# The causal mask of the second attention's scores: written into the bank by ScalarE instead of a TensorE product

## What was changed

In `score_b` the product of an identity with the mask, which opened each bank, is dropped. ScalarE copies an f32 mask into the bank (`prime`), all 512 columns in slots 0 to 3 and the two masked 128-column parts in slots 4 to 11, and the score products add onto it. In slots 4 to 11 the product of a head is split by keys: the unmasked half starts fresh, the masked half accumulates. The wait for the reader of slot `k - 2` moves from TensorE to ScalarE; TensorE waits for `primed`. In ScalarE's list the copy for slot `k + 1` stands right behind the exp of slot `k`.

```diff
-        identb = sb("identb", [P, P], BF16)
-        mask = sb("mask", [P, 4, P], BF16)
+        mask = sb("mask", [P, 4 * P])
...
+            def prime(b, k):
+
+                if k >= 2 or not there(b + 2):
+                    at_least(act, s_max["B"], SCORE_B * b + k - 1)
+                else:
+                    act.wait_ge(s_max["A"], SCORE_A * (b + 2) + 15 + k)
+                ps = score[k % 2]
+                if k < 4:
+                    act.activation(ps[:], mask[:], ACT.Copy).then_inc(primed, 1)
+                else:
+                    act.activation(ps[:].rearrange("p (h s) -> p h s", h=2)[:, :, P:S],
+                                   mask[:, 0:2 * P].rearrange("p (h s) -> p h s", h=2), ACT.Copy).then_inc(primed, 1)
...
+                if there(s - 1):
+                    prime(s - 1, 0)
                 for k in range(SCORE_B):
                     if there(s - 2):
                         exps_b(s - 2, k)
+                    if there(s - 1) and k < SCORE_B - 1:
+                        prime(s - 1, k + 1)
...
             split_high("B", LAST, 1)
+            prime(LAST - 1, 0)
+            prime(LAST - 1, 1)
             take_even("B", LAST - 2, 1)
             split_mid("B", LAST, 0)
+            prime(LAST - 1, 2)
             split_mid("B", LAST, 1)
+            prime(LAST - 1, 3)
             store_v_b(LAST)
-            for b in (LAST - 1, LAST):
-                for k in range(SCORE_B):
-                    exps_b(b, k)
...
+            for k in range(4, SCORE_B):
+                prime(LAST - 1, k)
+            for k in range(SCORE_B + 4):
+                if k < SCORE_B:
+                    prime(LAST, k)
+                if k >= 4:
+                    exps_b(LAST - 1, k - 4)
...
             def score_b(b, k):
 
-                if k >= 2:
-                    pe.wait_ge(s_max["B"], SCORE_B * b + k - 1)
-                elif there(b + 2):
-                    pe.wait_ge(s_max["A"], SCORE_A * (b + 2) + 15 + k)
+                pe.wait_ge(primed, SCORE_B * b + k + 1)
                 ps = score[k % 2]
...
-                pe.matmul(ps[:].rearrange("p (h s) -> p h s", h=n)[:, :, cols - P:cols], identb[:], mask[:, 0:n, :],
-                          start=True, stop=False, skip_group_check=True)
...
+                if k < 4:
+                    for i, h in enumerate(range(4 * k, 4 * k + 4)):
+                        mm = pe.matmul(ps[:, i * P:(i + 1) * P], B["Q"][b % 2][0:SHIFT, h, cut(0)],
+                                       B["K"][b % 2][0:SHIFT, h, 0:P], start=False, stop=i == 3, skip_group_check=True)
+                else:
+                    for i, h in enumerate(range(2 * k - 8, 2 * k - 6)):
+                        for keys in range(KT):
+                            mm = pe.matmul(ps[:, (2 * i + keys) * P:(2 * i + keys + 1) * P], B["Q"][b % 2][0:SHIFT, h, cut(1)],
+                                           B["K"][b % 2][0:SHIFT, h, cut(keys)], start=keys == 0, stop=i == 1,
+                                           skip_group_check=True)
                 mm.then_inc(s_mm["B"], 1)
```

More of the change, by code:

```diff
@@ L209, in program @@
         v_sb = {"A": sem("v_sbA"), "B": sem("v_sbB")}
+        primed = sem("primed")
         s_mm = {"A": sem("s_mmA"), "B": sem("s_mmB")}
@@ L587, in _ @@
                     break
+                if s == 1:
+                    act.wait_ge(consts, 4)
+                if there(s - 1):
+                    prime(s - 1, 0)
                 for k in range(SCORE_B):
@@ L615, in _ @@
             split_high("B", LAST, 1)
+            prime(LAST - 1, 0)
+            prime(LAST - 1, 1)
             take_even("B", LAST - 2, 1)
             split_mid("B", LAST, 0)
+            prime(LAST - 1, 2)
             split_mid("B", LAST, 1)
+            prime(LAST - 1, 3)
             store_v_b(LAST)
-            for b in (LAST - 1, LAST):
-                for k in range(SCORE_B):
-                    exps_b(b, k)
-                    if k == 8:
-                        take_even("B", b, 0)
-                take_even("B", b, 1)
+            for k in range(4, SCORE_B):
[5 more added lines that the diff above has]
+                    exps_b(LAST - 1, k - 4)
+                if k == 12:
+                    take_even("B", LAST - 1, 0)
+            take_even("B", LAST - 1, 1)
+            for k in range(SCORE_B):
+                exps_b(LAST, k)
+                if k == 8:
+                    take_even("B", LAST, 0)
+            take_even("B", LAST, 1)
         @block.vector
@@ L634, in _ @@
             dve.wait_ge(ld["ident"], 16)
-            dve.tensor_copy(identb[:], w["ident"][:]).then_inc(vconsts, 1)
             for i in range(2):
@@ L643, in _ @@
                                           AX.XY, ALU.add)
-            c.then_inc(vconsts, 1)
+            c.then_inc(vconsts, 2)
             dve.wait_ge(mm_set, 1)
@@ L1131, in score_b @@
             def score_b(b, k):
-                if k >= 2:
-                    pe.wait_ge(s_max["B"], SCORE_B * b + k - 1)
-                elif there(b + 2):
-                    pe.wait_ge(s_max["A"], SCORE_A * (b + 2) + 15 + k)
+                pe.wait_ge(primed, SCORE_B * b + k + 1)
                 ps = score[k % 2]
-                heads, cols, tile = (range(4 * k, 4 * k + 4), P, 0) if k < 4 else (range(2 * k - 8, 2 * k - 6), S, 1)
-                n = len(heads)
-                pe.matmul(ps[:].rearrange("p (h s) -> p h s", h=n)[:, :, cols - P:cols], identb[:], mask[:, 0:n, :],
-                          start=True, stop=False, skip_group_check=True)
-                for i, h in enumerate(heads):
-                    mm = pe.matmul(ps[:, i * cols:(i + 1) * cols], B["Q"][b % 2][0:SHIFT, h, cut(tile)],
-                                   B["K"][b % 2][0:SHIFT, h, 0:cols], start=False, stop=i == n - 1, skip_group_check=True)
+                if k < 4:
[8 more added lines that the diff above has]
+                                           skip_group_check=True)
                 mm.then_inc(s_mm["B"], 1)
@@ L1385, in _ @@
                     pe.wait_ge(vconsts, 5)
-                    pe.wait_ge(consts, 4)
                 if there(s - 2):
```

## What the kernel has to compute

```python
def _L0_attn_ref(x, in_proj_w, in_proj_b, out_proj_w, out_proj_b):
    ...
    scores = jnp.einsum('bqhd,bkhd->bhqk', q, k) * d ** (-0.5)
    scores = jnp.where(_mask(s)[None, None], -jnp.inf, scores)   # j > i is masked
    attn = jax.nn.softmax(scores, axis=-1)
    ctx = jnp.einsum('bhqk,bkhd->bqhd', attn, v).reshape(b, s, e)
    return ctx @ out_proj_w.T + out_proj_b
...
    x = x + _L0_attn_ref(_L0_cond_ref(x, cond_256, ...), ...)
    x = x + _L0_ffn_ref(_L0_cond2_ref(x, cond_256, ...), ...)
```

## The kernel as it stood

| what | value |
| --- | --- |
| time, median of 3 (range) | 416.81 us (414.65 to 416.94) |
| the profiled execution: time, span | 417.55 us, 415.8 us |
| granted TensorE clock, mean | 0.959 |
| TensorE busy (share of span) | 367.9 us (88%) |
| VectorE busy | 289.6 us (70%) |
| ScalarE busy | 225.6 us (54%) |
| GpSimd busy | 166.4 us (40%) |
| chain that ended last, by engine | PE 70%, DVE 12%, ACT 9%, issue 4% |
| mask products (L1140, 96 of them), busy | 29.9 us |

### One profiled run, no edit

The page is one execution under the profiler, slowest core; times in us unless marked ns, Lnnn a source line. Parts: engine busy times, 40 slices in busy tenths (PEclk is TensorE's granted clock), DMA queues, the critical chain, the costliest instruction groups (busy, mean ns, idle before and its releaser), DMA issues.

```text
span 415.8 us, 7801 instructions
## 1 busy us (share of the span) xinstructions
PE 367.9 (88%) x2930; PEld 251.7 (61%) x2930; DVE 289.6 (70%) x592; ACT 225.6 (54%) x455; POOL 166.4 (40%) x254
## 2 busy tenths in 40 slices
PE   4898798999879999999999999999799897969842
PEld 3763474877456666677677767676477554646431
DVE  7356569665795679688787979796979536586450
ACT  1712157118706865775687567757564876407520
POOL 1780103215403463636463646445323616704530
PEclk9978699999989999999999999999999999999885
DMA  7997000416242451517160715062410331520010
GB/s 244 261 259 240 8 8 1 124 31 163 52 110 76 91 135 48 121 47 177 43 147 8 205 38 130 18 188 67 102 32 22 85 85 50 135 70 3 2 51 25
DMA packets 34361, 38.47 MB, mean 93 GB/s; under 512 B 6988, under 2 KB 29900, under 8 KB 34324
## 3 DMA queue, kind: packets, MB, share of 16 engines
q1 hardware_dynamic: 31268, 28.80, 27.6%
q0 software_dynamic: 3056, 9.18, 7.4%
HBM read 9.35 MB, written 2.10 MB: 28 GB/s over the span
## 4 chain that ended last, share of the span: by engine, by line
PE 70%; DVE 12%; ACT 9%; issue 4%; POOL 2%; DMA 1%; ACTq 0%; DVEq 0%; POOLq 0%
PE side L986 13%; PE weighed L1195 11%; PE side L975 8%; PE side L1109 7%; PE scoreT L1157 6%; PE score L1127 5%; PE scoreT L1175 5%; PE score L1143 4%; ACT prob L477 4%; PE score L1140 3%; PE scoreT L975 3%; DVE nmaxA L790 2%; DVE nmaxB L790 2%; PE side L1289 2%; PE weighed L975 2%
## 5 line engine op out<-in xcount | busy, mean ns | idle before, releaser
L477 ACT ACTIVATE prob<-scoreT 128x512 f32<-128x512 f32 x224 | 131.4, 599 | 91.9 <-PE scoreT L1175 56.3
L790 DVE TENSOR_REDUCE nmaxA<-score 128x2 f32<-128x512 f32 x128 | 85.6, 684 | 53.0 <-PE score L1127 52.4
L341 POOL TENSOR_SCALAR_AFFINE_SELECT prob<-prob 128x256 f32<-128x256 f32 (+1 forms) x96 | 47.3, 501 | 66.9 <-ACT prob L477 66.1
L790 DVE TENSOR_REDUCE nmaxB<-score 128x2 f32<-128x512 f32 (+1 forms) x96 | 64.1, 679 | 13.7 <-PE score L1143 13.0
L1127 PE MATMUL score<-KA,QA 96*128 96x256 bf16 x256 | 49.8, 277 | 6.2 <-DVE nmaxA L790 6.2
L1157 PE MATMUL scoreT<-QA,KA 98*128 98x256 bf16 x256 | 48.9, 274 | 3.4 <-ACT prob L477 3.4
L351 POOL TENSOR_TENSOR rA<-fA,partA 128x512 f32<-128x512 f32 x16 | 18.5, 1157 | 56.6 <-ACT partA L463 56.6
L986 PE MATMUL side<-x,w_wqk 128*128 128x256 f32 x128 | 33.9, 397 | 6.2 <-DMA x<-xT_in 6.2
L1175 PE MATMUL scoreT<-QB,KB 98*128 98x256 bf16 (+1 forms) x256 | 37.1, 249 | 2.1 <-ACT prob L477 1.7
L1157 PEld LDWEIGHTS scoreT<-QA,KA 98*128 98x128 bf16 x256 | 21.7, 98 | 28.4 <-issue 10.4
L1143 PE MATMUL score<-KB,QB 96*128 96x128 bf16 (+1 forms) x256 | 37.0, 246 | 0.0
(11 more groups left out here) (175 smaller groups left out, 609.0 us busy)
## 6 DMA issues: line engine op xcount, KB each, us to landing
KA<-partA SPq DMA_DIRECT2D x40, 128.0 KB, 2.8
QA<-partA SPq DMA_DIRECT2D x40, 128.0 KB, 3.7
KB<-partB SPq DMA_DIRECT2D x40, 128.0 KB, 2.5
QB<-partB SPq DMA_DIRECT2D x40, 128.0 KB, 2.7
x<-xT_in POOLq DMA_DIRECT2D x8, 256.0 KB, 8.0
xres<-xo_in POOLq DMA_DIRECT2D x6, 256.0 KB, 5.5
y_out_dram<-ybuf POOLq DMA_DIRECT2D x5, 256.0 KB, 5.2
QA<-partA POOLq DMA_DIRECT2D x8, 128.0 KB, 3.1
```

Of the source, the lines that this page charges most:

```text
L341: pool.affine_select(out=block, in_=block, compare_op=ALU.is_ge, fill=0.0, base=0, pattern=[[0, 2 if i < 4 else 4], [1, P]], channel_multi ...
L477: act.activation(prob[unit % 2][:, at:at + 2 * S], scoreT[k % 2][:], ACT.Exp, scale=SCALE).then_inc(t_exp[n], 1)
L790: dve.tensor_reduce(to, score[k % 2][:].rearrange("p (h s) -> p h s", s=cols), AX.X, ALU.max, negate=True).then_inc(s_max[n], 1)
```

## Expected

The prediction took TensorE, busy for 88% of the span, to bound the kernel. It summed 6 us lost over six stages, 2 us more in the last stage and some 2 us absorbed to +6 us, 423 us, range 409 to 431 us.

## Timing with the edit

The edit cost 5.2% of the run time.

The kernel takes 439.70 us (median of 4, 438.75 to 441.10) where it took 416.88 us: 1.052 times as long, interval 1.047 to 1.056, 22.8 us slower. The profiled execution took 440.59 us, its span is 438.9 us.

What follows compares the result with a forecast made beforehand.

Steps and rivals of the forecast that it cites:

- a score product that waits for a copy that stands behind an exp: Second attention's scores: the copies join two loops, with no slack at the head of a stage; side product 1.9 us late.
- the one on the last stage: Last stage, scores 0.69 us apart: a copy and an exp make 0.95 us on ScalarE, eight times, 2 us more.
- the first side product of a step would come 1.9 us later: Head of a stage: ScalarE must finish four exps, a reading of the sums and four copies, 4.9 us plus 0.6 us waiting.
- the later slots would give back 0.11 us each: Eight later steps of a stage, with project work on TensorE: each gives back 0.11 us for its dropped 256-column mask product.
- six such steps, 6 us: Second attention's stages: about 1 us lost in each of six, 6 us in all.
- some 2 us for later waits that would swallow delays: Whole kernel: delays partly absorbed by later waits, taking some 2 us off the loss.
- The strongest way to the other side: ScalarE, busy only 54%, copies in idle time; TensorE keeps most of 14 us, 406 us; faster by over 1% given 0.25.
- 14 us: TensorE's 96 dropped mask products, 0.22 us for 512 columns and 0.11 us for 256: 1.76 us a batch, eight batches.

## Afterwards

### Why the prediction went the right way and fell short

The forecast was 423 us, 6 us slower, in a range of 409 to 431 us. The kernel took 439.7 us, 23 us slower.

**The main cause of the slowdown is a ring of waits in the tail, which runs from the second attention's slots of the last step to the end.** The forecast named one link of it, a score product that waits for a copy that stands behind an exp, and did not follow it round. The last batch's scores are taken in twelve slots: a score product for VectorE's maximum and, from slot 4 on, a transposed product for ScalarE's exp of the batch before. There ScalarE's list has the copy for slot k and then the exp of slot k - 4; TensorE's list has the score product of slot k and then the transposed product of slot k - 4. The score product waits for the copy, the transposed product stands behind the score product, the exp waits for the transposed product, and the next copy stands behind the exp. The four run one behind the other, in spite of two banks. A slot took 2.00 us where it had taken 0.65 us, and the tail grew from 74.0 to 89.1 us, 15.1 of the 23 us; 9.4 us of that is in the eight slots of the ring. With only the copy moved one slot ahead of the exp, and every copy still there, the tail took 79.6 us, 9.5 us less, and the kernel 431.0 us (beside 420.7 us for the kernel before on that chip). With the mask product back for the last two batches the tail took 74.0 us.

The Trainium skill, "PSUM — Partial Sum Buffer", section "Engine vs sequencer instructions", says that ScalarE's queue is strictly first in, first out and that matmuls start and complete in program order. The trace agrees: in the ring each copy starts about 0.50 us behind the exp ahead of it in ScalarE's list, and where a score product had waited 0.97 us for its copy, the transposed product behind it, which needs no copy, still started 0.40 us after it.

**The step that failed** was the one on the last stage: "a copy and an exp make 0.95 us on ScalarE, eight times: 2 us more". It added up one engine's work. Those eight slots lost 9.4 us instead, and the whole tail 15.1 us. ScalarE was busy for only 6.1 of 15.8 us there; what set the slot was the sum around the ring, on two engines. With the copies cut to four columns (176 ns instead of 387 and 599), the slot still took 1.79 us, less by just the 0.21 us that the copy had lost, and the tail 83.8 us. From the first score product of the last batch to its last it took 18.7 us (381.73 to 400.46) instead of 8.3 us (371.06 to 379.40). Another 2.6 us were lost ahead of that, where the batch before is scored; there the first score product waited 1.25 us for its copy.

**The clock was left out.** TensorE's granted clock fell to 0.50 just ahead of the ring, between a wait of 1.55 us and the end of one of 1.17 us, and stayed there through all of the ring, so that products cost more: 0.40 us from a score product to the transposed one instead of 0.23. With six more products in each slot, which nothing reads, the clock came back in the third slot, the slot fell from 2.00 to 1.59 us and the tail by 3.9 us. So the clock is about a quarter of the tail's loss (3.9 of 15.1 us, with two slots still at the lower clock); at the full clock the ring still takes 1.59 us a slot, so the clock is not the main cause. That the ring is what lowers it is not shown: with the copy moved one slot ahead the clock was 0.50 in these slots too. In one earlier stretch, the scores of the first attention in step 6, a lower clock cost 1.6 us with the same waits as before. With four-column copies that stretch kept the full clock and took 19.7 us, as before the change. With the six products added it kept it too, but then a lower clock cost the same 1.6 us in the second attention's slots right behind it. Whether the copies cause this stays open.

**The steps came out as forecast, in part by offset.** The forecast said that the first side product of a step would come 1.9 us later, because four copies and four exps stand in line on ScalarE, and that the later slots would give back 0.11 us each, with about 1 us lost per step. Measured: 1.76 us later, 0.69 us back (0.09 a slot), 1.07 us lost. With the four-column copies the second attention's slots of a step took 19.86 us instead of 20.63, so 0.77 us of it was the copies' own time. Two terms of the 1.9 us were off and offset each other: exps and copies followed each other at about 0.50 us where the forecast took 0.55 us (it halved the 1.09 us from the start of one exp to the end of the next, of which each is 0.60 us long), and ScalarE's longest wait among them was 0.81 us where the forecast had 0.6 us of waiting. The forecast counted six such steps, 6 us. There are five, 5.5 us, and in the first of these stages, where no exps of the second attention stand in the way, the slots won 0.4 us after a wait for the very first copy had cost 1.2 us: 6.3 us in all.

**No absorption shows.** The forecast took off some 2 us for later waits that would swallow delays. The first attention's slots between the steps took 20.30 us before and after, so what the second attention's slots lost stayed lost.

**The strongest way to the other side did not come.** It was that the copies run in ScalarE's idle time and TensorE keeps most of 14 us. ScalarE had the idle time, but it lay behind waits: TensorE waited 25.5 us for copies (a part of it VectorE's time, which the copies waited for), where its mask products had waited 4.7 us for VectorE.

What stays open: with the copies one slot ahead the tail is still 5.5 us over the kernel before. Of this 3.6 us lie ahead of the slots that were reordered, where the copies are as in the changed kernel, and 2.7 us in them; 0.8 us came back behind them. How much of the 2.7 us is ScalarE's time and how much the lower clock was not separated. No run here shows either that the copied mask is still in the sums of the last eight slots: there, between the copy and the product that adds onto it, the bank takes a product that starts its other half fresh. The times do not rest on it: with four-column copies and no mask the ring stood all the same.

### What to carry to other kernels

Before a job moves to an idle engine, write down the two lists in which it now stands and follow the waits round: if A's next item waits for B's last and B's next waits for A's last, the slot costs the sum of all links (here 1.59 us at full clock), however idle both engines look; the second bank did not help here. A job that only prepares a buffer belongs one slot ahead in its list, if its buffer is free by then, in front of the work whose input comes out of the other list; here that order alone was worth 9.5 us. And look at the ends of a pipeline by themselves: the tail held a quarter of the copies and two thirds of the loss.

### What the runs showed of the hardware

TensorE at the lower clock: in the changed kernel, from 385.62 to 401.40 us, it was busy for 9.97 of 15.78 us, in pieces with about 1 us of waiting in each slot but one, and the granted clock was 0.50 all through. With six more products in each slot it was at 1.00 from the fourth slot on, and the whole kernel was faster, 1.038 against 1.052 times the kernel before.

ScalarE's copies from SBUF into a PSUM bank took 599 ns for 512 columns, 387 ns for 256 and 176 ns for 4: (599 - 387) / 256 = 0.83 ns a column above a floor of about 0.17 us, the same 599 ns as an exp out of PSUM. The Trainium skill, "ScalarE: Activation LUTs", section "Rules for kernel authors", budgets about 0.3 us per ACTIVATE, with its bias as a pointer operand, and 0.83 ns per element. The slope agrees with this trace; these copies have no such bias, and their floor is lower.

Taking the mask product out of a slot with 256 masked columns saved 0.09 us (0.69 us in eight slots), less than the 0.11 us between its start and the next. In the same slots the two score products became four, with two more weight loads; that these take the 0.02 us was not measured by itself.
